# Curvature flow and residual convolutions on one core: scratch image in patch layout, later split and blend, earlier skip loads

**Trace summary.** The page is one execution under the profiler, slowest core; times in us unless marked ns, Lnnn a source line. Parts: engine busy times, 40 slices in busy tenths (PEclk is TensorE's granted clock), DMA queues, the critical chain, the costliest instruction groups (busy, mean ns, idle before and its releaser), DMA issues. The chain is left out here.

```text
span 40597.9 us, 445411 instructions
## 1 busy us (share of the span) xinstructions
PE 34779.5 (86%) x120896; PEld 22578.0 (56%) x120896; DVE 34223.0 (84%) x31730; ACT 33168.8 (82%) x33722; POOL 20444.4 (50%) x7685
## 2 busy tenths in 40 slices
PE   5888888888888888888888888888888888888999
PEld 3555555555555555555555555555555555554444
DVE  8999999999999999999999999999999999994111
ACT  5888889888888889888888889888888889885333
POOL 3555555555555555555555555555555555551000
PEclk9999999999999999999999999999999999999999
DMA  7555556555555555555555556555555556554333
GB/s 181 79 78 79 79 75 76 77 79 79 79 79 79 79 74 76 77 79 79 78 78 79 79 74 77 77 79 78 79 79 79 78 76 76 77 78 88 99 99 97
DMA packets 2728323, 3335.51 MB, mean 82 GB/s; under 512 B 2236356, under 2 KB 2236484, under 8 KB 2422212
## 3 DMA queue, kind: packets, MB, share of 16 engines
q1 hardware_dynamic: 2727364, 3324.78, 56.8%
HBM read 626.33 MB, written 301.47 MB: 23 GB/s over the span
## 5 line engine op out<-in xcount | busy, mean ns | idle before, releaser
L645 PE MATMUL tame_slot<-tame_split,tame_M 128*128 128x512 f32 x51200 | 15359.2, 422 | 5684.4 <-DVE tame_ux L516 3252.1
L645 PEld LDWEIGHTS tame_slot<-tame_split,tame_M 128*128 128x128 f32 x51200 | 9234.4, 192 | 11664.9 <-DVE tame_cross L516 3060.2
L645 PE MATMUL tame_slot<-tame_halo,tame_M 112*128 112x512 f32 x51200 | 14449.7, 404 | 0.0
L357 POOL TENSOR_TENSOR tame_split<-tame_U,tame_split 128x1024 fp32r<-128x1024 f32 x2560 | 6230.8, 2434 | 12957.1 <-ACT tame_split L392 12957.1
L645 PEld LDWEIGHTS tame_slot<-tame_halo,tame_M 112*128 112x128 f32 x51200 | 9855.4, 192 | 2544.4
L369 POOL TENSOR_TENSOR tame_ux<-tame_ux,tame_cross 128x1024 f32<-128x1024 f32 x2560 | 8063.4, 3150 | 436.3 <-POOL tame_ux L363 436.3
L363 POOL TENSOR_TENSOR tame_ux<-tame_ux,tame_uy 128x1024 f32<-128x1024 f32 x2560 | 6151.2, 2403 | 2695.9 <-DVE tame_uy L516 2695.9
L655 PE MATMUL tame_slot<-tame_uxy,tame_unit 128*128 128x512 f32 x10240 | 4962.0, 607 | 7.2 <-DVE tame_slot L539 7.2
L432 ACT ACTIVATE tame_slope<-tame_slope 128x2048 f32<-128x2048 f32 x2560 | 4894.9, 1912 | 0.0
L427 ACT ACTIVATE tame_slope<-tame_slope 128x1024 f32<-128x1024 f32 x2560 | 2717.5, 1062 | 2153.1 <-issue 2151.1
L558 DVE TENSOR_TENSOR tame_uyy<-tame_slot,tame_slope 128x1024 f32<-128x1024 f32 x2560 | 3135.7, 1225 | 1201.1 <-PE tame_slot L655 1189.8
(11 more groups left out here) (58 smaller groups left out, 36779.3 us busy)
## 6 DMA issues: line engine op xcount, KB each, us to landing
tame_halo<-tame_split SPq DMA_DIRECT2D x2560, 520.0 KB
tame_halo<-tame_split SPq DMA_DIRECT2D x2560, 260.0 KB
tame_halo<-tame_split SPq DMA_DIRECT2D x5120, 65.0 KB
xin<-mixed SPq DMA_DIRECT2D x672, 319.0 KB, 4.3
tame_U<-in_x SPq DMA_DIRECT2D x256, 512.0 KB, 3.7
tame_stage<-in_x SPq DMA_DIRECT2D x128, 1024.0 KB, 8.4
mixed<-tame_stage SPq DMA_DIRECT2D x1024, 128.0 KB, 2.5
out<-res SPq DMA_DIRECT2D x672, 192.0 KB
```

What stands on the lines that cost most here:

```text
L357: nc.gpsimd.tensor_tensor(split_rows(c, 1), half_rows(c), split_rows(c, 0).bitcast(F32), ALU.subtract).then_inc(lo_ready, 2)
L645: last = nc.tensor.matmul(ps[name][:, b * BANK:(b + 1) * BANK], M[0:lanes, matrix, :], rows(c, part)[:, b * y:(b + 1) * y, :], start=(n < ...
```

**Timings so far.**

| what | value |
|---|---|
| time, median of 3 runs | 40639.29 us (40620.17 to 40643.75) |
| profiled execution, its own time | 40599.69 us |
| span of the profile | 40597.9 us |
| granted TensorE clock, mean | 0.971 |
| busy share PE / DVE / ACT / POOL | 86% / 84% / 82% / 50% |
| one round, from the last blend of one to the last of the next but one, halved | 1139.6 us |
| idle time of DVE from 8240 to 9380 us, one round | 97.1 of 1140 us |
| first product of the convolutions | at 36969.4 us |
| DMA, share of 16 engines, round / convolutions | 0.59 / 0.36 |
| load of a skip image, 1 MB, issue to landing | 8.4 us |
| load of half an image, 0.5 MB, issue to landing | 3.7 us |

**Task.**

```python
# x: (8, 16, 512, 512) float32. Layer 0, 10 steps of a flow on each of 128 images:
ux, uy, uxx, uxy, uyy = 3x3 Sobel filters of u, once and twice, clipped to +-10
g2 = ux*ux + uy*uy
K = clip((uxx*uyy - uxy*uxy) / (max(1+g2, eps)**2 + eps), -5, 5)
Hm = clip(((1+uy*uy)*uxx - 2*ux*uy*uxy + (1+ux*ux)*uyy) / (2*sqrt(1+g2+eps)**3 + eps), -5, 5)
u = u + 0.01 * clip(alpha*K + beta*Hm, -1, 1)
u = pad(u[:, :, 1:-1, 1:-1], 1, mode="edge")      # after each step
x = 0.7*u + 0.3*x                                 # after 10 steps: the blend
# Layer 1, on the blended x, 16 channels, 3x3 kernels, zero padding:
out = conv(relu(conv(x, w1) + b1), w2) + b2 + x
```

**Modification.** The scratch image mixed is stored as the patches lie in on-chip memory, so the store of an image is one DMA of 8 KB a partition instead of ten with 256-byte pieces. The places of odd and even columns are swapped, in the input, the stencils and the edge copies. A convolution unit's load now gathers 256-byte pieces (1,024 for a full unit) in one to three DMAs; VectorE copies the two wrapped margins of each tile (wrap). Each product is one matmul over 512 columns and four over 256 instead of three over 512. The convolution loops of a batch are unrolled. In the flow, the split of a chunk (high on ACT, low on POOL) comes one period later, the blend moves from the start of VectorE's period to behind multiply_first, the scaling of the skip image from the end of period k-2's ACT work into the next period. In SyncE's period the wait for the blend, the load of the new half and the loads of skip images stand behind the exchange and edge copies; skip images 0 and 1 of a round are loaded nine steps ahead, 2 and 3 as before in periods 6 and 0 but at the end of SyncE's period.

```diff
 def place(c):
 
-    return c // 2 + c % 2 * (PC // 2)
+    return c // 2 + (1 - c % 2) * (PC // 2)
 
 
 def ring_runs():
 
 
-    left, right, top, bottom = place(PC - 2), place(0), (PR - 2) * PC, 0
+    left, right, top, bottom = place(PC - 1), place(1), (PR - 2) * PC, 0
     return [
         (left, PC // 2, 2 * PR, -1), (right, PC // 2, 2 * PR, 1),
         (top, 1, 2 * PC, -WIDE), (bottom, 1, 2 * PC, WIDE),
...
             def load_stage(r, i):
-                sp.wait_ge(stored[i % 2], r * (2 * STORES * 16) + (i // 2 * STORES * 16 + 16))
+                sp.wait_ge(stored[i % 2], r * 32 + (i // 2 * 16 + 16))
                 sp.sem_inc(stage_free, 1)
...
             def store(r, i):
-                rows = mixed[bass.ds(r // (C // SLOTS), 1), :, bass.ds(r % (C // SLOTS) * SLOTS + i, 1), :].rearrange(
-                    "b (y r) o w -> (b o r) y w", r=PR)
-                tile = stage[i % 2][:, :].rearrange("p (y x) -> p y x", x=PX)
-                for to, col, x0, n in ([(PX + k * PX, k, 0, PX) for k in range(PC)]
-                                       + [(1, PC - 1, 0, PX - 1), (PX + PC * PX, 0, 1, PX - 1)]):
-                    sp.dma_start(rows[:, :, to:to + n],
-                                 tile[place(col):P:PC, :, x0:x0 + n]).then_inc(stored[i % 2], 16)
+                image = mixed[bass.ds(r // (C // SLOTS), 1), :, bass.ds(r % (C // SLOTS) * SLOTS + i, 1), :, :]
+                sp.dma_start(image.rearrange("b r o g c -> (b r o) g c"), stage[i % 2][:, :]).then_inc(stored[i % 2], 16)
 
             def period(t, k, kind, r):
-                closing = kind in ("closing", "last")
-                c = k - 3
-                if exists(kind, c) and ends(kind, c):
-                    sp.wait_ge(blended, r * CHUNKS + (c % CHUNKS + 1))
-                    sp.sem_inc(stage_done, 1)
-                    if goes_on(kind, c):
-                        load_half(r + 1, c % CHUNKS)
-                for i, there in ((0, closing and k == 0), (1, closing and k == 1), (2, closing and k == 6),
-                                 (3, kind in ("opening", "tail") and k == 0)):
-                    if there:
-                        load_stage(r, i)
...
                     edge_rows(t, c)
+                closing = kind in ("closing", "last")
+                if k == 6 and closing:
+                    load_stage(r, 2)
+                if k == 0 and kind in ("opening", "tail"):
+                    load_stage(r, 3)
+                if k in (6, 7) and kind in ("first", "opening"):
+                    load_stage(0 if kind == "first" else r + 1, k - 6)
+                c = k - 3
+                if exists(kind, c) and ends(kind, c):
+                    sp.wait_ge(blended, r * CHUNKS + (c % CHUNKS + 1))
+                    sp.sem_inc(stage_done, 1)
+                    if goes_on(kind, c):
+                        load_half(r + 1, c % CHUNKS)
                 c = k - 4
                 if exists(kind, c) and ends(kind, c) and c % 2:
...
-                if exists(kind, k - 3) and goes_on(kind, k - 3):
-                    low(t, k - 3)
+                if exists(kind, k - 4) and goes_on(kind, k - 4):
+                    low(t, k - 4)
...
                     log_power(t, k - 1)
                 if exists(kind, k):
                     copy_ux(t, k, fresh)
+                if exists(kind, k - 3) and ends(kind, k - 3):
+                    scale(r, k - 3)
...
                     copy_uyy(t, k, fresh)
-                if exists(kind, k - 3) and goes_on(kind, k - 3):
-                    next_high(t, k - 3, kind, r)
+                if exists(kind, k - 4) and goes_on(kind, k - 4):
+                    next_high(t, k - 4, kind, r)
                 if exists(kind, k):
                     square_uxy(t, k, first)
                     logs(t, k)
-                if exists(kind, k - 2) and ends(kind, k - 2):
-                    scale(r, k - 2)
...
 
             def period(t, k, kind, r):
-                if exists(kind, k - 3) and ends(kind, k - 3):
-                    blend(t, k - 3, r)
...
                     multiply_first(t, k)
+                if exists(kind, k - 3) and ends(kind, k - 3):
+                    blend(t, k - 3, r)
                 if exists(kind, k - 1):
                     curvature_k(t, k - 1)
...
+    def rows_of(u):
+
+        first, last = max(u * NEW - 1, 0), min(u * NEW - 1 + IN, H)
+        cuts = [first] + [y for y in range(first + 1, last) if y % PR == 0] + [last]
+        return [((a - (u * NEW - 1)) * C, a, b - a) for a, b in zip(cuts, cuts[1:])]
+
+    def loads_before(u):
+
+        return sum(len(rows_of(w)) for w in range((u - 1) % BUFS + 1, u + 1, BUFS))
+
+    EACH_BATCH = [loads_before(UNITS - 1 - BUFS + j) for j in range(BUFS)]
...
+            def load(b, u):
+                signal = x_top_in if u == 0 else x_bottom_in if u == UNITS - 1 else x_in[(u - 1) % BUFS]
+                for p0, y, n in rows_of(u):
+                    rows = mixed[bass.ds(b, 1), y % PR:y % PR + n, :, :, y // PR * PX:(y // PR + 1) * PX]
+                    sp.dma_start(source(u)[p0:p0 + n * C, PX:PX + W],
+                                 rows.rearrange("b r c g x -> (b r c) g x")).then_inc(signal, 16)
...
+                for u in list(range(BUFS + 1)) + [UNITS - 1]:
+                    load(b, u)
+                for u in range(UNITS):
+                    store(b, u)
+                    if 1 <= u < UNITS - 1 - BUFS:
...
-                for dst, cols in ((PX, slice(0, W)), (1, slice(W - PX, W - 1)), (PX + W, slice(1, PX))):
+                for dst, cols in ((PX, slice(0, W)), (1, slice(HALF - PX, HALF - 1)),
+                                  (PX + W, slice(HALF + 1, HALF + PX))):
...
+            def wrap(b, u):
+                t, n = source(u), len(rows_of(u)) * 16
+                if u == 0:
+                    dve.wait_ge(x_top_in, b * n + n)
+                elif u == UNITS - 1:
+                    dve.wait_ge(x_bottom_in, b * n + n)
+                else:
+                    j = (u - 1) % BUFS
+                    dve.wait_ge(x_in[j], b * (16 * EACH_BATCH[j]) + 16 * loads_before(u))
+                nc.vector.tensor_copy(t[:, 1:PX], t[:, HALF:HALF + PX - 1])
+                nc.vector.tensor_copy(t[:, PX + W:PX + W + PX - 1], t[:, PX + HALF + 1:PX + HALF + PX]).then_inc(
+                    x_wrapped, 1)
...
+                wrap(b, 0)
+                wrap(b, 1)
+                for u in range(UNITS):
+                    if u + 2 < UNITS:
+                        wrap(b, u + 2)
+                    residual(b, u)
...
             def product(out_ps, weights, cols, src):
-                for dx in range(K):
-                    last = nc.tensor.matmul(out_ps, weights[:, dx, 0:cols], src[:, dx * PX:dx * PX + W],
-                                            start=(dx == 0), stop=(dx == K - 1))
+                nc.tensor.matmul(out_ps, weights[:, 1, 0:cols], src[:, PX:PX + W], start=True, stop=False)
+                for dx, half, at in ((0, 0, PX + HALF), (0, 1, 0), (2, 0, 2 * PX + HALF), (2, 1, PX)):
+                    last = nc.tensor.matmul(out_ps[:, half * HALF:(half + 1) * HALF], weights[:, dx, 0:cols],
+                                            src[:, at:at + HALF], start=False, stop=(dx == 2 and half == 1))
...
+            def hidden(b, u):
+                pe.wait_ge(x_wrapped, count(b, u))
+                pe.wait_ge(new_hidden, count(b, u) * 3)
+                product(ph[u % 2][:, :], W1, P, source(u)).then_inc(hidden_product, 1)
...
-    patches = np.asarray(x).reshape(B * C, PY, PR, PX, PC // 2, 2).transpose(0, 2, 5, 4, 1, 3).reshape(B * C, P, COLS)
+    patches = np.asarray(x).reshape(B * C, PY, PR, PX, PC // 2, 2)[..., ::-1]
+    patches = patches.transpose(0, 2, 5, 4, 1, 3).reshape(B * C, P, COLS)
...
-    mixed = nc.dram_tensor("mixed", (B, H, C, MIXED), F32, kind="Internal").ap()
+    mixed = nc.dram_tensor("mixed", (B, PR, C, PC, COLS), F32, kind="Internal").ap()
...
-    return result.results[0]["out"].reshape(B, C, H, PC, PX).swapaxes(3, 4).reshape(B, C, H, W)
+    blocks = result.results[0]["out"].reshape(B, C, H, 2, PC // 2, PX)[:, :, :, ::-1]
+    return blocks.transpose(0, 1, 2, 5, 4, 3).reshape(B, C, H, W)
```

More of the change, by code:

```diff
@@ L31 @@
 SPLIT = BEFORE + RUN + BEFORE
-MIXED = (PC + 2) * PX
 SMOOTH, DIFF = [1, 2, 1], [-1, 0, 1]
@@ L104, in curvature_flow @@
 def curvature_flow(nc, keep, semaphores, x, alpha, beta, stencils, mixed, tame):
-    B, H, C, _ = mixed.shape
+    B, _, C, _, _ = mixed.shape
     IMAGES = B * C
@@ L120, in curvature_flow @@
     BODY = 2 * CHUNKS
-    STORES = PC + 2
     MATRICES = 2 * len(ORDER)
@@ L350, in _ @@
             for j in range(2):
-                sp.wait_ge(stored[j], ROUNDS * (2 * STORES * 16) + 16)
+                sp.wait_ge(stored[j], ROUNDS * 32 + 16)
         @block.gpsimd
@@ L684, in residual_convolutions @@
 def residual_convolutions(nc, mixed, w1, b1, w2, b2, out):
-    B, H, C, _ = mixed.shape
-    W = PC * PX
+    B, C = out.shape[:2]
```

(98 more changed lines are left out.)

**Forecast.** Within a round VectorE was taken to set the pace, in the convolutions TensorE's columns. 40639 us before, less 1150 us in the flow, plus 60 us in the convolutions, gave about 39550 us, range 38900 to 40050.

**After the run.** The edit saved 2.7% of the run time.

The changed kernel takes 39531.49 us (39516.49 to 39543.58, four runs) against 40630.49 us before, timed beside it. The ratio is 0.9729, 95% interval 0.9712 to 0.9746: 2.7% faster. The forecast was 39550 us, in a range of 38900 to 40050.

What follows compares the result with a forecast made beforehand.

Steps and rivals of the forecast that it cites:

- The gain lies in the stalls at a round's end: End of each 1139.6 us round: some 65 us of stalls, falling to 28 us; the 13.3 us periods between stay unchanged.
- the flow's gain: Over the whole flow: 37 us saved a round times 31, about 1150 us.
- the cost in the convolutions: Convolutions at the end: four more matmuls a unit and 1,024-piece loads may add 0.1 us to each of 672 units, 60 us.
- The row copy (the last edge copy, on which the blend waits) lands before the blend's new place: Round's end: copy issued at 9037.25 us lands some 3 us later; new place at 9040.9 us, so edge copies nearly there.
- VectorE's other losses follow from these waits: Round's end: beyond 44 us of blend waits, the rest of 65 us follows from them (late products, clock 0.82 to 0.94).
- Sparing SyncE the 6 to 8 us of a store: Round's end: SyncE no longer spends 6 to 8 us issuing a store; no separate gain was given.
- The late skip images: Round's end: skip images 2 and 3 arrive some 10 us after ScalarE reaches the scaling, leaving about 20 us a round.
- The strongest way to a slower kernel: Convolutions: 256-byte pieces make loads the limit, 7.6 us a unit, losing 1650 us, program 41140 us; chance of slower 0.06.

**Why the prediction was right, and which terms were off.**

The main cause of the gain is the order of work where a round of four images ends, and in it the place of the blend: behind VectorE's first multiplication instead of at the start of its period. This was measured on the changed kernel with the loads of skip images 2 and 3 ahead of the exchange (the copies of neighbours' rows), which takes 39472.43 us, as long as the changed kernel within the noise. With the blend, and the scaling of the skip image on which it waits, put back in it and the rest of the new order kept, it took 40466.56 us, 994 us more; the kernel before takes 40579 us beside them. Blend and scaling were put back together, not one at a time. The new order without the new scratch layout took 39619 us, the layout without the order 40479 us. The move of the blend alone, in the old order, and the earlier loads of skip images 0 and 1 alone were not run; with the blend at its old place these loads, the later split and SyncE's new order together left the time at 0.9972 of the kernel before.

**The gain lies in the stalls at a round's end: right.** The prediction put 65 us of stalls on each round of 1139.6 us and left the periods between at 13.3 us. Between the ends of rounds VectorE was as busy as before (484.35 against 484.60 us in 500 us), and the whole gain of the flow, 1069.6 us, is 34.5 us for each of 31 rounds, where the prediction said 37. That the sum came within 19 us of the time is partly luck: it had the flow's gain 80 us too large and the cost in the convolutions 45 us too large, and these two work against each other.

**The row copy (the last edge copy, on which the blend waits) lands before the blend's new place: nearly.** The prediction read from a steady stretch that this copy goes out 3.7 us before the place is reached, and took some 3 us for its landing. At a round's end it takes longer. In the kernel after, the one below let its blend go 7.9 us after it was issued, though it went out 4.4 us before VectorE reached the blend; the one of two periods earlier took 5.9 us.

```profile
6997.40 0.68 SPq L295 DMA_DIRECT2D tame_U<-tame_U  x1
...
7005.33 1.23 DVE L511 SCALAR_TENSOR_TENSOR tame_stage<-tame_U,tame_stage 128x1024 f32<-128x1024 f32 x1 [3.58 <-DMA tame_U<-tame_U]
```

So the blends still wait 301.2 us for these copies, 65 times, where they waited 1153.6 us before.

**That VectorE's other losses follow from these waits: right, and larger than the prediction let show.** With the blend at the start of the period a wait of 10.01 us also kept TensorE idle for 11.32 us, since the multiplication for which it waits before its next derivative (term_uxy) came behind the blend; over the whole run TensorE waited 1669.2 us for that multiplication. With the blend in mid-period it waited 30.1 us for it, and 389.6 us for curvature_k, which now stands behind the blend. There a wait of 6.73 us left TensorE idle for 3.83 and 2.11 us, because it still had a derivative to form. Behind the gaps of 11.32 and 3.83 us TensorE ran at the lower of its two clock levels (granted clock 0.50, and 1.00 before them), four matmuls with the halo in 1.91 us instead of 1.11; over the whole run its mean granted clock was 0.972 with the blend at the start and 0.982 with the blend in mid-period. In two runs that differ only by the place of the blend and the scaling, 994 us apart, 582 us were waits of the blends and about 390 us were VectorE's waits for TensorE at two operations (946.3 to 1202.3 us and 319.5 to 453.0 us). How much of the 390 us is the late restart and how much the lower clock no run separates. The Trainium skill says of this, in "TensorE: Matmul & The Clock Gate", section "HAM oscillation — how this bites in real kernels", that waits between bursts of matmuls drop the clock so that the next burst begins at the low rate. The trace agrees, with the 1.91 us after the gaps of 11.32 and 3.83 us.

**Sparing SyncE the 6 to 8 us of a store: a small part.** The prediction named it as part of the gain and gave it no size. The layout with its store in one DMA, under the old order, brought 100 us of 1099 (ratio 0.9974, 0.9964 to 0.9983). Under the new order the ten-DMA store with the old layout took 90 us more from first to last blend (34505.4 against 34415.3 us). About 640 us of issue time went from SyncE with the single DMA, and its wait for the blend grew by 675 us, from 1172.1 to 1847.4: under the old order it had been issuing in time in which it would otherwise have waited.

**The late skip images: right in kind, too high in size.** The prediction said that skip images 2 and 3, asked for behind the row copy, keep ScalarE waiting some 10 us each, 20 us a round. ScalarE waits 446.2 us in 63 places, 7.1 us each, 14 us a round. But that is no gain to be had by asking earlier: with both loads put ahead of the exchange this wait vanished, the blends' wait for edge copies rose from 301 to 737 us, and the time was the same (ratio 0.9726 against 0.9729). SyncE then stood still for 382 us, 64 times, for the store of the buffer that the image overwrites, with the exchange and the edge copies behind it.

**What the sum did not have: the companions.** The blend in mid-period is worth its whole gain only with two other parts of the change. With the split of the new image into its high and low part left in its old period, ScalarE waited 1478 us for halves whose load can only be asked for after the blend, and the kernel took 40253 us. With SyncE's wait for the blend left ahead of the exchange it took 40183 us. By what each still gains over the kernel before timed beside it, 358 and 429 us, each gives back some 740 and 670 of the 1099 us.

**The convolutions: right in kind, the term too large.** Predicted +60 us, measured +14.5 us. A unit takes 5.17 us instead of 5.15. The columns are the same, in ten matmuls a unit instead of six. VectorE's copies of the margins (0.18 us each, two a unit) fit into its idle time. The strongest way to a slower kernel, loads in 256-byte pieces setting the pace at 7.6 us a unit, did not come (7.6 us was read from no row): a load of 256 KB lands in 4.6 us, where 319 KB in long rows took 4.3, VectorE waits for such loads 19.4 us in all, and the DMA share went from 0.36 to 0.38. The Trainium skill gives 512 bytes as the least transfer for full rate, in "DMA: Bandwidth & Descriptors", section "Specifications". No run here shows that rate for itself; at 0.38 of the engines' time it did not matter.

**What to carry to other kernels.**

Look not only at how long an operation waits but at what stands behind it in the same engine's order: a wait ahead of the operation that frees another engine's buffer stops both, and a wait behind it stops one. When an operation with a late input is moved back, follow its consumers one period on (here the load, the split and the queue that waits for it), since each left in its old place can take back most of the gain. A late load is best priced by where it would go: in one in-order queue, asking for it earlier may only delay the copies behind it, above all where the load must first wait for the store of what its buffer held.

**What the runs showed that was not expected.**

- Moving two megabyte loads a round from the end of SyncE's period to its start changed which engine waits (397 us on the scaled image against 436 us more on edge copies, beside 382 us in which SyncE waited for stores) and left the time level, 39472 against 39531 us, ratios 0.9726 and 0.9729.
- Putting the blend back at the start of the period, with its scaling before it, added 582 us to its own waits and 994 us to the time, 1.7 times as much.
- Twice as many and shorter matmuls for a part of each product, 256 columns after 512, cost no time that the timeline can show beyond 0.02 us a unit; their weight loads of 190 ns stay behind the matmuls.
